# All queries projected first, in groups of four batches, kept in memory and read back by the attention loop

**Profiler page.** How to read it: one execution, slowest core, us unless ns; L and a number is a source line. 1 busy time by engine, 2 the same in 40 slices (tenths; PEclk the granted TensorE clock), 3 DMA queues, 4 the chain that set the end, 5 groups by cost and what they waited for, 6 DMA issues and landing times.

```text
span 1938.9 us, 31864 instructions
## 1 busy us (share of the span) xinstructions
PE 1720.1 (89%) x10213; PEld 1363.0 (70%) x10213; DVE 1172.9 (60%) x2637; ACT 824.2 (43%) x2215; POOL 579.8 (30%) x460
## 2 busy tenths in 40 slices
PE   5899999999999999999999999999999977777776
PEld 4687878787878778777777878787878864333332
DVE  3556666667666766676767676767676654233332
ACT  2454544545455454545454445454545531111111
POOL 1133333333333333333333333333333321222222
PEclk9999999999999999999999999999999997888888
DMA  7300101010000000000000000000000046899985
GB/s 236 130 19 20 32 16 32 18 34 22 25 23 23 23 23 23 23 23 23 23 23 23 23 23 23 23 23 23 23 19 15 16 127 226 283 311 302 296 279 133
DMA packets 43297, 146.09 MB, mean 75 GB/s; under 512 B 5930, under 2 KB 11332, under 8 KB 36100
## 3 DMA queue, kind: packets, MB, share of 16 engines
q1 hardware_dynamic: 36004, 127.63, 20.1%
q0 software_dynamic: 7264, 18.09, 4.0%
HBM read 121.16 MB, written 24.54 MB: 75 GB/s over the span
## 4 chain that ended last, share of the span: by engine, by line
PE 55%; DMA 14%; DVE 14%; issue 9%; ACT 5%; DVEq 0%; POOL 0%; POOLq 0%; SPq 0%; ACTq 0%
PE bank L1149 42%; DMA out_rows<-ysum,si 13%; PE bank L1100 6%; DVE probTl L811 4%; ACT prob L671 3%; DVE negmax L801 2%; DVE xs L795 2%; ACT probTh L678 2%; PE bank L1141 1%; PE bank L1047 1%; DVE st L785 1%; DMA f_q<-in_wquery 1%; PE bank L1277 1%; DVE qpTl L900 1%; PE bank L1167 1%
## 5 line engine op out<-in xcount | busy, mean ns | idle before, releaser
L602 POOL TENSOR_TENSOR prob<-prob,rinv 112x1500 f32<-112x1500 f32 x128 | 344.3, 2690 | 775.4 <-DVE rinv L806 775.4
L671 ACT ACTIVATE prob<-bank,negmax 112x375 f32<-112x375 f32 x512 | 290.9, 573 | 366.1 <-DVE negmax L801 365.6
L801 DVE TENSOR_REDUCE negmax<-bank 112x1 f32<-112x375 f32 x512 | 263.3, 543 | 256.2 <-PE bank L1149 250.1
L678 ACT CAST probTh<-bank 125x448 fp32r<-125x448 f32 x384 | 205.1, 534 | 316.2 <-PE bank L1100 314.7
L1100 PEld LDWEIGHTS bank<-ident,prob 112*125 112x125 f32 x1536 | 221.0, 188 | 111.8 <-DVE probTl L811 100.9
L1100 PE MATMUL bank<-ident,prob 112*125 112x112 f32 x1536 | 234.3, 275 | 72.5 <-DVE probTl L811 72.5
L811 DVE TENSOR_TENSOR probTl<-bank,probTh 125x448 fp32r<-125x448 f32 x384 | 232.4, 618 | 60.6 <-ACT probTh L678 59.2
L1149 PE MATMUL bank<-w_oh,ctxTh 128*112 128x512 f32 x512 | 219.6, 429 | 2.1 <-DVE ctxTl L817 2.1
L1149 PE MATMUL bank<-w_ol,ctxTh 128*112 128x512 f32 x512 | 205.1, 401 | 0.0
L1149 PE MATMUL bank<-w_oh,ctxTl 128*112 128x512 f32 x512 | 204.7, 400 | 0.0
L1149 PE MATMUL bank<-kvTh,qpTh 128*112 128x376 f32 x512 | 188.0, 367 | 8.6 <-ACT prob L671 6.9
(11 more groups left out here) (142 smaller groups left out, 3135.7 us busy)
## 6 DMA issues: line engine op xcount, KB each, us to landing
w13s<-in_w SPq DMA_DIRECT2D x32, 1536.0 KB, 8.0
w2s<-in_w SPq DMA_DIRECT2D x32, 768.0 KB, 10.1
f_q<-in_wquery SPq DMA_DIRECT2D x16, 544.0 KB, 5.5
n_rows<-n2w SPq DMA_DIRECT2D x32, 252.0 KB, 2.4
xs<-in_x SPq DMA_DIRECT2D x32, 224.0 KB, 2.7
x<-in_x SPq DMA_DIRECT2D x32, 224.0 KB, 2.6
out_rows<-x SPq DMA_DIRECT2D x32, 224.0 KB, 2.3
kvin<-in_ctx SPq DMA_DIRECT2D x32, 187.5 KB
```

The lines of the kernel that those rows point to most:

```text
L602: nc.gpsimd.tensor_tensor(prob[n % PB][:, :, :], prob[n % PB][:, :, :], rinv[:, n % 2, :].rearrange("s (h l) -> s h l", l=1).broadcast_to( ...
L671: nc.scalar.activation(prob[n % PB][:, j, :], banks[bank][0:S, 0:L], ACT.Exp, bias=negmax[:, n % 2, j:j + 1], accum_out=rsum[:, n % 2, j:j ...
L678: nc.scalar.copy(probTh[:, j, :], banks[bank][0:LP, 0:QT]).then_inc(prob_upper, 1)
L801: nc.vector.tensor_reduce(negmax[:, n % 2, j:j + 1], banks[bank][0:S, 0:L], AX.X, ALU.max, negate=True).then_inc(max_done, 1)
```

**Timings so far.**

| what | value |
|---|---|
| median of 3 runs | 1934.91 us (1932.67 to 1942.44) |
| span of the profiled execution | 1938.9 us |
| PE (TensorE) busy | 1720.1 us, 89% |
| DVE (VectorE) busy | 1172.9 us, 60% |
| ACT (ScalarE) busy | 824.2 us, 43% |
| one group in the loop (normalisations of the same unit start at 1439.73 and 1532.38) | 92.65 us |
| 800 to 889 us: PE, DVE, ACT, POOL busy | 83.14, 63.31, 44.33, 30.43 us |
| first matmul of the first projection | 72.65 us |
| DMA in the first 72.6 us | 244 GB/s |
| loads of `woutput` (`f_o`), all in that time | 16 of 320.0 KB |
| `qrl` subtraction, 128x224, DVE | 381 ns |
| `prob` normalisation, 112x1500, POOL | 2690 ns |
| `probTh` cast, ACT, and `probTl` subtraction, DVE, 125x448 | 534 and 618 ns |

**Computes.**

```python
# x (32, 112, 512), ctx (32, 375, 128), H=16 heads, R=64
def _L0_xattn_ref(hidden_q, kv_c, Wq, w_kc_q, w_kc_kv, W_qr, W_kr, Wo):
    q_hk = (hidden_q @ Wq.T).reshape(b, s, H, K)
    q_big = jnp.einsum('bshk,hkq->bshq', q_hk, w_kc_q)
    kv_rope = kv_c * cos[None] + _rotate_half(kv_c) * sin[None]
    q_r = jnp.einsum('bshq,hqr->bhsr', q_big, W_qr)
    k_r = jnp.einsum('bld,hdr->bhlr', kv_rope, W_kr)
    attn = jax.nn.softmax(jnp.einsum('bhsr,bhlr->bhsl', q_r, k_r), axis=-1)
    ctx_c = jnp.einsum('bhsl,bld->bhsd', attn, kv_rope)
    ctx_lat = jnp.einsum('bhsd,hkd->bshk', ctx_c, w_kc_kv)
    return ctx_lat.reshape(b, s, H * K) @ Wo.T

x = x + _L0_xattn_ref(_layernorm(x), ctx_512, ...)
x = x + _L0_ffn_ref(_layernorm(x), ...)   # 64 experts, the best 8 of each token, 64 places each
```

**Modification.** A stage before the attention loop projects the queries of all 32 batches, four at a time (448 columns), stages them in `qst` and stores them in DRAM (`qp_rows`, fp32). In this stage the output weights are folded too, one or two in each round; before, they were folded together with the query weights. The attention loop loads the queries of each unit two units ahead (`qpf`) and splits them into upper and lower part (`qsplit`: a cast on ScalarE, a subtraction on VectorE). The constants are loaded from ScalarE's queue. The first two expert weight pairs are loaded after the first group.

```diff
@@ body_steps
-    queries = {0: [(None, 0), ("qr", 4), ("qr", 5)], 1: [("qp", 4), ("qr", 6), ("qp", 5)],
-               2: [("qr", 7), ("qp", 6), ("qp", 7)],
-               5: [("qr", 0), ("qr", 1), ("qp", 0)], 6: [("qr", 2), ("qp", 1), ("qr", 3)],
-               7: [("qp", 2), (None, 0), ("qp", 3)]}
...
+            if j == 1 and (t + 1 < NQ or not last):
+                s.append(("qsplit", t + 1))
...
+def project_steps(first, last):
+    s = []
+    for m in range(2 * HP):
+        k, n = divmod(m, HP)
+        i, r = divmod(n, 2)
+        more = not (last and k)
+        s.append(("qr", m))
+        if more and not r:
+            s.append(("ln1a", (k, i)))
+        if m or not first:
+            s.append(("qp", m - 1))
+            s += [("store", m - 1)] if (m - 1) % 2 else []
+        if more:
+            s.append((("ln1b", "ntr")[r], (k, i)))
+        if n in (2, 6):
+            s.append(("fo", (k, n // 4)))
...
@@ SyncE
+                    elif kind == "store":
+                        g, c = of_pair(p, n)
+                        for j in range(2):
+                            bank, m = plan.use(region, turn(region, p), "qp", n, j)
+                            sp.wait_ge(free[bank], m + 1)
+                        sp.dma_start(qp_rows[bass.ds(g * PG, PG), :, c * QT:(c + 1) * QT].rearrange("b p c -> p b c"),
+                                     qst[c % 2][:, :, :, :].rearrange("p b h s -> p b (h s)")).then_inc(qs_out[c % 2], 16)
+            def load_unit(g, n):
+                i, q = divmod(n, QB)
+                sp.dma_start(qpf[n % 2][:, :], qp_rows[batch(g, i), :, q * QT:(q + 1) * QT]).then_inc(qp_in[n % 2], 16)
@@ ScalarE
+                elif kind == "qsplit":
+                    act.wait_ge(qp_in[n % 2], (g * (NQ // 2) + n // 2) * 16 + 16)
+                    nc.scalar.copy(qpTh[n % 2][:, :, :], qpf[n % 2][:, :].rearrange("p (h s) -> p h s", s=S)
+                                   ).then_inc(q_upper, 1)
...
                 elif kind == "qp":
-                    for j in range(2):
-                        bank, m = plan.use(region, turn(region, g), "qp", n, j)
-                        act.wait_ge(ready[bank], m + 1)
-                        nc.scalar.copy(qpTh[:, 2 * n + j, :], banks[bank][:, 0:GT]).then_inc(qp_upper, 1)
+                    bank, m = plan.use(region, turn(region, g), "qp", n, 0)
+                    act.wait_ge(ready[bank], m + 1)
+                    rows, h = quarter(act, g, n)
+                    nc.scalar.copy(rows[:, :, h, :], banks[bank][:, 0:PT].rearrange("p (b s) -> p b s", s=S)
+                                   ).then_inc(free[bank], 1)
@@ VectorE
+                elif kind == "qp":
+                    bank, m = plan.use(region, turn(region, g), "qp", n, 1)
+                    dve.wait_ge(ready[bank], m + 1)
+                    rows, h = quarter(dve, g, n)
+                    nc.vector.tensor_copy(rows[:, :, h + 1, :], banks[bank][:, 0:PT].rearrange("p (b s) -> p b s", s=S)
+                                          ).then_inc(free[bank], 1)
+                elif kind == "qsplit":
+                    dve.wait_ge(q_upper, g * NQ + n + 1)
+                    nc.vector.tensor_tensor(qpTl[n % 2][:, :, :], qpf[n % 2][:, :].rearrange("p (h s) -> p h s", s=S),
+                                            qpTh[n % 2][:, :, :].bitcast(F32), ALU.subtract).then_inc(q_split, 1)
@@ TensorE
-                    split(banks[bank][:, 0:GT], [(wq_rh[:, c, h], wq_rl[:, c, h], nTh[:, c, :], nTl[:, c, :])
+                    split(banks[bank][:, 0:PT], [(wq_rh[:, c, h], wq_rl[:, c, h], nTh[k][:, c, :], nTl[k][:, c, :])
                                                  for c in range(DCH)]).then_inc(ready[bank], 1)
...
-                    qh, ql = (x[:, q * HQ + j, i * S:(i + 1) * S] for x in (qpTh, qpTl))
+                    if j == 0:
+                        pe.wait_ge(q_split, g * NQ + n + 1)
+                    qh, ql = (x[n % 2][:, j, :] for x in (qpTh, qpTl))
                     split(banks[bank][0:S, 0:LE], [(qh, ql, kvTh[i % 2][:, :], kvTl[i % 2][:, :])]
                           ).then_inc(ready[bank], 1)
```

More of the change, by code:

```diff
@@ L48 @@
 FR = 4
+PG = 4
+PT = PG * S
+NPP = B // (2 * PG)
 RING = 4
@@ L68, in body_steps @@
         ahead = i < GB and not (last and i == GB - 1)
-        more = queries.get(t, []) if not (last and t >= HQ) else []
-        low = []
         def has(n):
@@ L113, in body_steps, with fold_steps @@
         s += [("n2tr", normed)] if normed is not None else []
[L114 to L119, removed]
+    return s
+def fold_steps():
     s = [("rope", 0)]
[L122 to L134, removed]
+    for u in range(H + 1):
+        s += [("fa", u)] if u < H else []
+        s += [("fb", u - 1)] if u else []
+        i, r = divmod(u - 1, 3)
+        if 0 <= i < PG:
+            s.append((("ln1a", "ln1b", "ntr")[r], i))
+        if u == 8:
+            s.append(("wkr", 0))
+    return s
+def project_steps(first, last):
[14 more added lines that the diff above has]
+            s.append(("fo", (k, n // 4)))
+        if last and k and n == 3:
+            s += [("kvtr", 0), ("kvsplit", 0)]
+        if last and k and n == 6:
+            s.append(("qsplit", 0))
+    return s + ([("qp", 2 * HP - 1), ("store", 2 * HP - 1)] if last else [])
 class Banks:
@@ L206, in attention_then_experts @@
     n2_rows = nc.dram_tensor("n2_rows", (TOK + P, ROW), F32, kind="Internal").ap()
+    qp_rows = nc.dram_tensor("qp_rows", (B, P, H * S), F32, kind="Internal").ap()
     plan = Banks()
-    plan.region("first", first_steps(), 1)
-    plan.region("fold", fold_steps(), H // FR)
-    plan.region("project", project_steps(), 1)
+    plan.region("fold", fold_steps(), 1)
+    plan.region("phead", project_steps(True, False), 1)
+    plan.region("pbody", project_steps(False, False), NPP - 2)
+    plan.region("plast", project_steps(False, True), 1)
     plan.region("head", body_steps(True, False), 1)
@@ L219, in attention_then_experts @@
                 + [("bank", (1 + E // NPL, OUT))], 1)
+    outs_before = plan.before("head", 0, OUT)
     UP, HTR, GTR, DOWN = 0, 2, 4, 6
@@ L302, in attention_then_experts, with qm, fm @@
         run = am("run", [S, E])
+        proj = ExitStack()
+        def qm(name, shape, dt=F32):
+            return proj.enter_context(nc.sbuf_tensor(name, shape, dt))
+        wq_rh = qm("wq_rh", [P, DCH, H * R], F32R)
+        wq_rl = qm("wq_rl", [P, DCH, H * R], F32R)
+        wkrh = qm("wkrh", [P, HP, DC], F32R)
+        wkrl = qm("wkrl", [P, HP, DC], F32R)
+        nTh, nTl = [], []
+        for i in range(2):
+            nTh.append(qm(f"nTh{i}", [P, DCH, PT], F32R))
+            nTl.append(qm(f"nTl{i}", [P, DCH, PT], F32R))
+        qrh = [qm(f"qrh{i}", [P, PT], F32R) for i in range(2)]
+        qrl = [qm(f"qrl{i}", [P, PT], F32R) for i in range(2)]
+        xs = [qm(f"xs{i}", [S, D]) for i in range(2)]
+        fold = ExitStack()
+        def fm(name, shape, dt=F32):
+            return fold.enter_context(nc.sbuf_tensor(name, shape, dt))
+        f_kr = fm("f_kr", [P, HP, DC])
+        f_a = [fm(f"f_a{i}", [P, R]) for i in range(2)]
+        f_q = [fm(f"f_q{i}", [P, QCH * K + QCH * R + D]) for i in range(FR)]
+        fold.close()
+        f_o = [qm(f"f_o{i}", [P, DC + D]) for i in range(2)]
+        qst = [qm(f"qst{i}", [P, PG, HQ, S]) for i in range(2)]
+        proj.close()
         soft = ExitStack()
@@ L335, in attention_then_experts @@
         EARLY = 2
[L336 to L339, removed]
+        w13s, w2s = {}, {}
+        tail = ExitStack()
+        tail.enter_context(nc.sbuf_tensor("below_early", [P, BELOW], F32))
+        for i in range(EARLY):
+            w13s[i] = tail.enter_context(nc.sbuf_tensor(f"w13s{i}", [P, 2, DCH, 2 * FF], F32))
+            w2s[i] = tail.enter_context(nc.sbuf_tensor(f"w2s{i}", [FH, 2, 2, D], F32))
+        tail.close()
+        for i in range(EARLY, RING):
+            w13s[i] = em(f"w13s{i}", [P, 2, DCH, 2 * FF])
+            w2s[i] = em(f"w2s{i}", [FH, 2, 2, D])
         place = em("place", [P, EP])
@@ L444, in turn, with of_pair, nT_at, quarter @@
         def turn(region, g):
-            return g - 1 if region == "body" else 0
+            return g - 1 if region in ("body", "pbody") else 0
+        def of_pair(p, m):
+            return 2 * p + m // HP, m % HP // 2
+        def nT_at(region, n):
+            return (0, n) if region == "fold" else ((n[0] + 1) % 2, n[1])
+        def quarter(eng, p, n):
+            g, c = of_pair(p, n)
+            if n % 2 == 0 and not (isinstance(p, int) and 4 * p + 2 * (n // HP) + c // 2 == 0):
+                eng.wait_ge(qs_out[c % 2], (4 * p + 2 * (n // HP) + c // 2) * 16)
+            return qst[c % 2][:, :, :, :], n % 2 * 2
@@ new lines, in ln1_batch, with parts @@
+        def ln1_batch(region, p, n):
+            if region == "fold":
+                return n, n % 2
+            k, i = n
+            return (2 * p + k + 1) * PG + i, i % 2
+        def parts(eng, region_steps):
```

(157 more changed lines are left out.)

296 lines of the change are left out of this document (125 added, 171 removed).

**Effect.** Run time went up by 2.3%.

The changed kernel takes 1984.97 us (1978.88 to 1988.25) against 1937.05 us before, on the same chip: ratio 1.0233, 95% interval 1.0198 to 1.0269. It is 2.3% slower; the lower end of the interval is just under 2%. The forecast was 1872 us. Of the runs told further down, one execution of the changed kernel with a short normalisation took 3969.56 us and stays out of its ratio.

A forecast was written before the change was run, and what follows sets the result against it. TensorE was taken to set the attention loop's pace. In us, 1935 - 282 (loop) + 250 (projection stage) - 8.5 (first group's projection) - 21 (first-stage loads) gave 1873; expected 1872, range 1842 to 1906.

The forecast's parts named there:

- the price of the split: Attention loop: cast and subtraction of 448 columns per unit mostly hide, adding 1.5 us a group, to 75 us.
- the 282 us forecast: Attention loop: sixteen groups each save 17.65 us, 282 us in all.
- The saving inside the loop: Attention loop: eight units without projection take about 73.5 us against 92.65 us for a group that projects.
- The price outside the loop: Before the loop: 250 us added for projection, less 8.5 us for the first group's projection and 21 us of DMA.
- The projection stage: Before the loop: 64 rounds of 3.4 us, 218 us, with transposed batches and output folds 250 us.
- The first stage: Start of the kernel: bound by DMA, it loses loads of 16 x 320 KB, 21 us at 244 GB/s.
- 220 had been summed: Before the loop: 250 us added, less 8.5 us for the first group's projection and 21 us of first-stage loads.
- The other side: Loop group takes 79.5 us instead of 75, a projection round 3.7 us; kernel about 1965 us; slower given 0.04.
- the lost filler: Attention loop: projection had filled TensorE's waits; losing it, with the new splits, makes a group 79.5 us instead of 75.

**Why the prediction was wrong.**

**The main cause.** The change is 48 us slower because splitting the queries in the attention loop costs 95 us, and half of that comes from collisions of VectorE with GpSimd that the split makes dearer. Without the loads and the split in the loop the changed kernel takes 1889.5 us, some 48 us less than the kernel before.

In each unit GpSimd multiplies 112x1500 probabilities for 2.69 us, and some of VectorE's SBUF-to-SBUF instructions do not finish until it has: the subtraction that splits the keys takes 2.53 us instead of 0.55, a mask of 64 columns 2.26 instead of 0.19. The subtractions that make the lower part of the transposed probabilities queue behind them. In the group that was looked at, TensorE waits 1.3 to 1.8 us five times, and behind three of these waits its granted clock is at half, 1.2 GHz, for some 3.5 us. With GpSimd started only when this work of VectorE is done, and nothing left out, the changed kernel takes 1833.0 us instead of 1985.0, the kernel before 1838.4 instead of 1937.1. The collisions that this removes thus cost 152 us after the change and 98.5 us before it. That difference, 53 us give or take 10, is as large as the whole loss of 48 us; with the later start the two kernels are level (ratios 0.9458 and 0.9476 to the kernel before, with overlapping intervals). With a normalisation of 8 columns a head, which leaves next to nothing to collide with, the changed kernel is the faster one by 25 us (1812.6 against 1837.6 us).

The Trainium skill ("SBUF — State Buffer", section "Who interferes with whom") describes this as one pair of SBUF ports that VectorE and GpSimd share: whoever comes second is blocked until the first instruction ends, and a `tensor_tensor` of VectorE with both inputs in SBUF is among those that contend. The trace agrees: `kvl`, the subtraction that splits the keys, with two SBUF inputs, ends 0.4 us after the normalisation's end, and a subtraction of nearly the same size that reads PSUM ran beside it in 0.55 us.

**The step that failed: the price of the split.** The prediction priced the cast and the subtraction of the queries at 1.5 us a group, since VectorE and ScalarE had room. Measured, they cost 6.2 us a group: the loop's mean group is 80.36 us with them and 74.19 us without (the run without them leaves out the loads as well; these were not tried alone). The missing 4.7 us times sixteen groups are 75 us, which is the loop's whole error: it took 1275.7 us from the first to the last normalisation, and the 1482.8 us of the kernel before less the 282 us forecast would have been 1201. The busy times had been right (633 ns on VectorE for one subtraction). What a busy share does not show is the order: VectorE comes to the subtraction after two score reductions, before ScalarE has made the cast, and stands idle for 1.27 us. In the changed kernel's timeline of DVE the third and fourth reduction of the unit (one row) come behind the split:

```profile
749.90 0.99 DVE L888 TENSOR_REDUCE negmax<-bank 112x1 f32<-112x375 f32 x2
752.19 0.63 DVE L990 TENSOR_TENSOR qpTl<-qpf,qpTh 128x448 fp32r<-128x448 f32 x1 [1.29 <-ACT qpTh L784]
752.73 1.00 DVE L888 TENSOR_REDUCE negmax<-bank 112x1 f32<-112x375 f32 x2
```

The scores for the third had been finished at 751.05 us. With GpSimd started later the split with its handover costs 3.0 us a group (70.94 against 67.91 us). A part of these 3.0 us is still collision, since the split's own subtraction took 815 ns on average there and not 633. That the handover and not the work is the larger part of the rest is read from the trace only; no run tried another place for it.

The other half comes through the collisions, and for the most part through the clock. In the changed kernel the key subtraction starts 0.57 us into the normalisation and takes 2.53 us; without the split its median is 1.95 us. TensorE's wait behind it then is 0.82 instead of 1.67 us, and the group runs at a mean granted clock of 1.00 instead of 0.94. Over the loop, TensorE's busy time for the same 6107 matmuls is 1137 us with the split and 1081 us without; with GpSimd later it is 1082 and 1067 us. The prediction had no term for the clock.

**The saving inside the loop was right as work.** The prediction took 73.5 us for a group without projection and without split, from four units of the last group, against 92.65 us with it: 19.15 us. Measured were 74.19 us in the changed kernel without the split against 93.40 us in the kernel before, 19.2 us. With GpSimd started later TensorE is busy 86.3 us in a group before and 68.9 us after, so 17.4 us of it are work.

**The price outside the loop was set too low.** The projection stage took 258 us (67.03 to 325.24 us of the span) instead of 250, so matmuls of 448 columns had been priced well. The first stage was the miss: the prediction held it to be bound by DMA and took the loads of the output weights off it, down to some 52 us. It took 67.03 us. From 20 us on TensorE was busy without a break but the last 1.2 us, with 3.2 us for each head's weights, and it folded them at half the pace of the kernel before. The rows show the two steps of one head, first before and then after the change; from start to start the first step takes 0.83 and then 1.71 us:

```profile
55.30 1.00 PE L1173 MATMUL bank<-f_a,f_q 128*128 128x64 f32 x8
56.13 0.83 PE L1162 MATMUL bank<-f_q 128*128 128x64 f32 x6
```

```profile
56.20 1.91 PE L1188 MATMUL bank<-f_a,f_q 128*128 128x64 f32 x8
57.91 1.49 PE L1177 MATMUL bank<-f_q 128*128 128x64 f32 x6
```

The kernel before folded at the slow pace up to 34 us of its span, the changed one throughout, and its first projection matmuls follow each other at 0.37 instead of 0.21 us up to 72.4 us. One thing that differs is that the output folds (512 columns) no longer stand between the small matmuls. That this is the reason was not tried, and the granted clock is given as 1.00 for both stretches. Together the two stages are some 24 us (the first normalisation came 245 us later than before, and 220 had been summed), and 7 us more lie behind the loop, of which no run says anything (that stretch varies from 367 to 378 us over the eight profiled kernels).

**The other side was named, and given too small a chance.** The prediction's strongest case against itself had the new splits and the lost filler make a group 79.5 us, and the kernel 1965 us; the group was 80.36 us, and slower was given 0.04. That the size nearly hit is in part luck, since half of it came through collisions and the clock, which the case did not name. Lost filler explains little: with GpSimd started later TensorE is idle only 2.7 us a group with no filler at all.

**Sum.** 1873 us were forecast; 75 us for the split, 24 us for the first two stages and 7 us behind the loop bring it to 1979 us; the profiled execution took 1983.1 us and the median is 1985 us. The rest is the start of the sum: 1935 us, where the profiled span before is 1938.9 us.

**What to carry to other kernels.**

Before adding an SBUF-to-SBUF instruction to VectorE, look at the durations of those it already has. A minimum far below the median (546 and 1552 ns for the key subtraction, before the change) was here the sign that it waits for GpSimd inside its own busy time, and then VectorE's busy share does not tell its room. If GpSimd has slack, let it wait on the semaphore of VectorE's short work: such waits were worth 5% of the kernel before and nearly 8% of the changed one. And price a cast on one engine followed by a subtraction on another by its handover in both queues, not by its two durations.

**What the runs showed of the hardware that was not expected.**

VectorE's blocked time is shown as busy time, not as idle time: with the same instructions it was busy 59.25 us in a group of the changed kernel and 50.12 us once GpSimd started later. A small instruction is held up as well as a large one: the mask has one input of 64 columns and took 2.26 us, as long as the rest of the normalisation, which ran from 736.15 to 738.84 us. Other small ones were not: a replacement in 64 columns (`rest`) took 0.21 us within the same normalisation.

```profile
736.38 0.21 DVE L960 MATCH_REPLACE8 rest<-e,ex 112x64 f32<-112x64 f32 x1
736.63 2.26 DVE L962 TENSOR_SCALAR mask<-rest 112x64 f32<-112x64 f32 x1
738.81 0.15 DVE L963 RECIPROCAL rse<-se 112x1 f32<-112x1 f32 x1
```

The clock's part was unexpected too. In one group of the changed kernel three waits of TensorE, of 1.67, 1.67 and 1.78 us, were followed by some 3.5 us at half the clock (0.51 over the 3.5 us behind the first), and the waits of 1.31 and 1.29 us were not. The length of the wait alone does not decide it: without the split, a wait of 1.71 us was followed by a granted clock of 1.00. What else it takes, no run here shows.
